# Layer 1's attention weights are prepared by GpSimd inside layer 0's pipeline

## What was changed

GpSimd's work on the weights is cut into three functions. Layer 0 calls them at its head as before. For layer 1 they are called in steps 12, 15 and 18 of layer 0's pipeline, and ScalarE's value terms of layer 1 in step 16. In layer 1 GpSimd begins with the value forms; its wait for the image norm's shift is gone.

```diff
@@ -784,28 +784,27 @@
             gp.wait_ge(S["consts_loaded"], 16)
             gp.wait_ge(S["params_loaded"], 80)
             nc.gpsimd.memset(sb[:, MT:MT + 128], 0.0).then_inc(S["zeroed"], 1)
-            for L in range(NL):
-                gp.wait_ge(S["weights_loaded"], 80 * (L + 1))
-
-
+
+            def combine_weights():
 
                 for j, op in ((0, add), (1, sub)):
                     o = VW + NQ * j
                     tt(sb[0:32, o:o + 64], sb[0:32, o:o + 64], sb[0:32, VF + 64 * j:VF + 64 * j + 64], op)
                     last = nc.gpsimd.tensor_scalar(sb[0:32, o:o + 64], sb[0:32, o:o + 64], 0.5, None, mult)
                 last.then_inc(S["v_summed"], 1)
-
-                q, k = QK, QK + 2 * NA
                 for j in range(4):
                     o, p = QK + NA * j, QKF + 32 * j
                     tt(sb[0:64, o:o + 32], sb[0:64, o:o + 32], sb[0:64, p:p + 32], add if j % 2 == 0 else sub)
                     ts(sb[0:64, o:o + 32], sb[0:64, o:o + 32], 0.5, None, mult)
-                kh = [[32, KJ], [1, 32]]
-                for o, p in ((q, P_QS), (k, P_KS)):
+
+            kh, fa = [[32, KJ], [1, 32]], [[96, KJ], [1, 32]]
+
+            def score_products(L):
+
+                n = NA
+                qr, qi, kr, ki = QK, QK + n, QK + 2 * n, QK + 3 * n
+                for o, p in ((qr, P_QS), (kr, P_KS)):
                     tt(at(o, kh), at(o, kh), at(PR + L * PROW + p, [[0, KJ], [1, 32]]), add)
-                n = NA
-                fa = [[96, KJ], [1, 32]]
-                qr, qi, kr, ki = q, q + n, k, k + n
                 tt(sb[:, QT:QT + n], sb[:, qr:qr + n], sb[:, kr:kr + n], mult)
                 tt(sb[:, QT + n:QT + 2 * n], sb[:, qi:qi + n], sb[:, ki:ki + n], mult)
                 tt(at(AF + 32, fa), at(QT, kh), at(QT + n, kh), add)
@@ -813,17 +812,26 @@
                 tt(sb[:, QT + n:QT + 2 * n], sb[:, qi:qi + n], sb[:, kr:kr + n], mult)
                 tt(at(AF + 64, fa), at(QT + n, kh), at(QT, kh), sub)
 
+            def score_forms():
+
                 ts(at(AF + 96 + 32, [[96, KJ - 1], [1, 64]]), at(AF + 96 + 32, [[96, KJ - 1], [1, 64]]), 128.0, None, mult)
                 ts(sb[:, AF + 32:AF + 96], sb[:, AF + 32:AF + 96], cst(C_MASK, 1), 64.0, mult, mult)
                 nc.gpsimd.tensor_tensor(at(AF, fa), at(AF + 32, fa), at(AF + 64, fa), sub).then_inc(S["a_form"], 1)
 
+            gp.wait_ge(S["weights_loaded"], 80)
+            for L in range(NL):
+
+
+
+                if L == 0:
+                    combine_weights()
+                    score_products(L)
+                    score_forms()
 
                 n = NQ
                 gp.wait_ge(S["v_terms"], L + 1)
                 if L == 0:
                     gp.wait_ge(S["t_ready"], 1)
-                else:
-                    gp.wait_ge(S["shift_ready"], L + 1)
                 vr, vi, pr, pi = VW, VW + n, PW, PW + n
                 tmp, fr, fi = BF, BF + n, BF + 2 * n
                 col = lambda o: sb[:, o:o + n]
@@ -891,6 +899,13 @@
                     for kind, k in powers(i):
                         if kind == "again":
                             power(L, kind, k)
+                    if L == 0 and i == AHEAD + 9:
+                        gp.wait_ge(S["weights_loaded"], 160)
+                        combine_weights()
+                    if L == 0 and i == AHEAD + 12:
+                        score_products(1)
+                    if L == 0 and i == AHEAD + 15:
+                        score_forms()
                     if second_round(i - 1) is not None:
 
                         q = second_round(i - 1)
@@ -917,6 +932,16 @@
             def load_table(function):
 
                 nc.scalar.activation(sb[:, SPARE:SPARE + 1], sb[:, EPSC:EPSC + 1], function)
+
+            def value_terms(L):
+
+                act.wait_ge(S["v_summed"], L + 1)
+                n = NQ
+                w_v, w_p = sb[:, VP + 2 * L:VP + 2 * L + 1], sb[:, VP + 2 * L + 1:VP + 2 * L + 2]
+                nc.scalar.activation(sb[:, BF:BF + n], sb[:, VW:VW + n], ACT.Copy, scale=w_p).then_inc(S["vp_ready"], 1)
+                nc.scalar.activation(sb[:, BF + 2 * n:BF + 3 * n], sb[:, PW:PW + n], ACT.Identity, bias=w_p)
+                act.wait_ge(S["vp_ready"], L + 1)
+                nc.scalar.activation(sb[:, VW:VW + n], sb[:, VW:VW + n], ACT.Identity, bias=w_v).then_inc(S["v_terms"], 1)
 
             act.wait_ge(S["eps_set"], 1)
             load_table(ACT.Sqrt)
@@ -942,13 +967,7 @@
 
                     act.wait_ge(S["params_loaded"], 80)
                     nc.scalar.activation(sb[0:96, SEL:SEL + 512].bitcast(bf16), sb[0:96, SELF:SELF + 1024], ACT.Copy).then_inc(S["sel_cast"], 1)
-                act.wait_ge(S["v_summed"], L + 1)
-                n = NQ
-                w_v, w_p = sb[:, VP + 2 * L:VP + 2 * L + 1], sb[:, VP + 2 * L + 1:VP + 2 * L + 2]
-                nc.scalar.activation(sb[:, BF:BF + n], sb[:, VW:VW + n], ACT.Copy, scale=w_p).then_inc(S["vp_ready"], 1)
-                nc.scalar.activation(sb[:, BF + 2 * n:BF + 3 * n], sb[:, PW:PW + n], ACT.Identity, bias=w_p)
-                act.wait_ge(S["vp_ready"], L + 1)
-                nc.scalar.activation(sb[:, VW:VW + n], sb[:, VW:VW + n], ACT.Identity, bias=w_v).then_inc(S["v_terms"], 1)
+                    value_terms(0)
 
 
                 act_std(act, 32)
@@ -1003,6 +1022,8 @@
                     last.then_inc(S["acc_used"], 1)
                 rows_copy(KP_COUNT[L] - 1)
                 for i in range(STEPS):
+                    if L == 0 and i == AHEAD + 13:
+                        value_terms(1)
                     if 0 <= i - AHEAD - 3 < NM:
                         k = L * NM + i - AHEAD - 3
                         act.wait_ge(S["zc_psum"], k + 1)
```

## The computation

```python
def _fno_layer(x, conv_w, skip_w, oh, ow, inner_norm=False, act=False):
    skip = _fourier_resize(jnp.einsum('bixy,oi->boxy', x, skip_w), oh, ow)
    xf = _spectral_conv(x, conv_w, oh, ow)      # rfft2, product on low modes, irfft2
    ...
xn = _inorm(xa, norm1_w, norm1_b)
k = _fno_layer(xn, Kcw, Ksw, Hs, Ws)
q = _fno_layer(xn, Qcw, Qsw, Hs, Ws)
v = _fno_layer(xn, Vcw, Vsw, H, W)
scores = jnp.einsum('bntk,bnsk->bnts', qf, kf) / np.sqrt(Hs * Ws)
p_attn = jax.nn.softmax(scores, axis=-1)
av = jnp.einsum('bnts,bnsk->bntk', p_attn, vf)
p = _fno_layer(av, Pcw, Psw, H, W)
a = _inorm(p + xa, attn_w, attn_b)
m = _fno_layer(_inorm(a, ...), m0cw, m0sw, H, W, inner_norm=True, act=True)
m = _fno_layer(m, m1cw, m1sw, H, W, inner_norm=True, act=False)
x = x + _inorm(m, ...) + a
```

## The kernel as it stood

| what | value |
|---|---|
| time, median of 3 runs (lowest to highest) | 816.88 us (801.87 to 861.17) |
| profiled execution, its time | 800.23 us |
| span of its slowest core | 798.4 us |
| spans of the 8 cores | 779.4 to 798.4 us |
| PE busy | 631.8 us (79%) |
| DVE busy | 543.4 us (68%) |
| POOL busy | 325.8 us (41%) |
| ACT busy | 249.7 us (31%) |
| chain that ended last, by engine | PE 55%, DVE 26%, POOL 5%, ACT 3% |

### One profiled run, no edit

The page is one execution under the profiler, slowest core; times in us unless marked ns, Lnnn a source line. Parts: engine busy times, 40 slices in busy tenths (PEclk is TensorE's granted clock), DMA queues, the critical chain, the costliest instruction groups (busy, mean ns, idle before and its releaser), DMA issues.

```text
span 798.4 us, 22924 instructions; the slowest of 8 cores (779.4 to 798.4 us)
## 1 busy us (share of the span) xinstructions
PE 631.8 (79%) x9432; PEld 459.4 (58%) x9432; DVE 543.4 (68%) x1610; ACT 249.7 (31%) x625; POOL 325.8 (41%) x482
## 2 busy tenths in 40 slices
PE   1648499989899866695999898975129999887997
PEld 1634265559788756544555697765102333577984
DVE  3579779966756979897999677798672333444550
ACT  0511202222446556220122235656302222411210
POOL 3508549962743465563699547445100000100000
PEclk9969789999958657797999999995558999989996
DMA  8266411112000000882111045300079996285001
GB/s 196 87 142 79 98 41 51 51 54 63 5 3 5 4 13 1 166 118 56 31 53 50 14 110 136 83 2 0 0 173 250 209 207 106 53 165 113 13 13 30
DMA packets 114170, 60.74 MB, mean 76 GB/s; under 512 B 61126, under 2 KB 104753, under 8 KB 113937
## 3 DMA queue, kind: packets, MB, share of 16 engines
q1 hardware_dynamic: 111762, 58.17, 35.4%
q10 hardware_dynamic: 2304, 1.10, 0.6%
HBM read 47.56 MB, written 8.72 MB: 70 GB/s over the span
## 4 chain that ended last, share of the span: by engine, by line
PE 55%; DVE 26%; POOL 5%; DMA 4%; ACT 3%; issue 3%; SPq 3%; ACTq 1%; DVEq 0%; POOLq 0%
PE bank L1279 6%; PE bank L1245 5%; PE bank L1499 4%; PE bank L1481 4%; DVE low_columns L513 3%; PE bank L1396 3%; PE bank L1223 3%; DVE low_columns L462 2%; PE bank L1258 2%; PE bank L1364 2%; DMA x_tiles<-scratch_x 2%; POOL low_columns L875 2%; PE bank L1308 2%; PE bank L1411 2%; PE bank L1416 2%
## 5 line engine op out<-in xcount | busy, mean ns | idle before, releaser
L863 POOL TENSOR_TENSOR columns<-columns 128x128 f32<-128x128 f32 (+1 forms) x264 | 119.1, 452 | 49.0 <-DVE columns L1640 47.3
L1640 DVE TENSOR_TENSOR columns<-bank,columns 128x384 f32<-128x384 f32 (+1 forms) x264 | 124.2, 542 | 8.1 <-PE bank L1245 7.7
L756 POOL TENSOR_TENSOR columns<-columns 128x132 f32<-128x132 f32 (+4 forms) x70 | 50.1, 716 | 119.4 <-DVE columns L1690 83.1
L875 POOL TENSOR_TENSOR low_columns<-low_columns 128x8 f32<-128x8 f32 (+1 forms) x32 | 64.8, 2028 | 14.2 <-DVE low_columns L399 12.4
L1245 PE MATMUL bank<-columns,low_columns 96*128 96x384 bf16 (+1 forms) x264 | 60.9, 332 | 4.8 <-DVE columns L1640 1.6
L1036 ACT ACTIVATE columns<-bank,low_columns 128x128 f32<-128x128 f32 x128 | 48.0, 455 | 36.1 <-PE bank L1364 22.8
L1279 PE MATMUL bank<-columns 128*32 128x128 f32 (+1 forms) x1584 | 56.9, 277 | 2.2 <-POOL columns L863 1.8
L913 POOL MEMSET columns<- 128x4160 f32 x1 | 3.6, 3567 | 124.5 <-DVE low_columns L1871 124.5
L363 PE MATMUL bank<-low_columns 128*128 128x8 f32 (+2 forms) x72 | 15.1, 330 | 44.8 <-DVE low_columns L513 29.3
L1588 DVE TENSOR_TENSOR columns<-columns,bank 128x1024 f32<-128x1024 f32 x42 | 48.0, 1212 | 2.6 <-PE bank L1204 2.5
L1279 PEld LDWEIGHTS bank<-columns 128*32 128x32 f32 x1584 | 40.0, 110 | 15.8 <-ACT columns L1001 10.8
(11 more groups left out here) (225 smaller groups left out, 1375.7 us busy)
## 6 DMA issues: line engine op xcount, KB each, us to landing
x_tiles<-scratch_x SPq DMA_DIRECT2D x28, 268.0 KB, 8.4
columns<-in_w3r SPq DMA_DIRECT2D x14, 520.0 KB, 5.5
columns<-in_w3i SPq DMA_DIRECT2D x14, 520.0 KB, 7.4
columns<-scratch_xb SPq DMA_DIRECT2D x32, 192.0 KB
scratch_xn<-columns SPq DMA_DIRECT2D x8, 512.0 KB, 6.0
columns<-scratch_xn SPq DMA_DIRECT2D x8, 512.0 KB, 10.6
x_tiles<-scratch_x SPq DMA_DIRECT2D x32, 67.0 KB, 5.7
low_columns<-in_x SPq DMA_DIRECT2D x4, 512.0 KB, 7.4
```

What stands on the lines that cost most here:

```text
L756: link(nc.gpsimd.tensor_tensor(o, a, b_, op), gp, "pool")
L863: nc.gpsimd.tensor_tensor(form(1), form(0), form(1), add).then_inc(S["comb_ready"], 1)
L875: nc.gpsimd.tensor_tensor(r, r, at(ROOT, [[0, n]]), ALU.pow).then_inc(S["rstd_ready"], 1)
L1640: v.tensor_tensor(sb[:, o:o + n], bank[(0, 1, 2, 7)[c % 4]][:, 0:n], sb[:, x:x + n], mult).then_inc(S["bx_ready"], 1)
```

## Expected

The prediction took DVE and PE to bound the head of layer 1. Its terms, +5 +1.5 -3.6, made about 3 us slower on a profiled 800.23 us; with runs spreading upward it forecast 806 us, range 797 to 820.

## Measured

Change in run time: +2.7%.

The change made the kernel slower: 820.86 us median of 4 runs (819.02 to 825.30). Before stood at 813.43 us median of 4 runs, the three of above and one more. The ratio is 1.0268, 95% interval 1.0227 to 1.0310, about 21 us. It leaves out executions in which the cores of one die ran at a lower granted clock than the others, which is why it is larger than the ratio of the two medians.

What follows compares the result with a forecast made beforehand.

Steps and rivals of the forecast that it cites:

- Slower, by about 3 us, within 2%: Whole kernel: about 3 us slower on a profiled 800.23 us; chances within 2% 0.88, slower by more 0.08, faster 0.04.
- New collisions of the value forms at their new place: Beside layer 0's last sums and the group norm: the value forms moved there cost 1 to 2 us of new collisions.
- The head of layer 1 freed of collisions: Head of layer 1: with POOL idle, three small DVE operations (L385, L386, L1558) lose about 3.6 us, all on the chain.
- A stall at step 16 of 4 us on the chain: Layer 0's pipeline: eight products, about 7 us, go ahead of step 16's power and delay the sum PE wants by 4 us.
- 1 us for the other two parts: Layer 0's pipeline: the other two parts of the weight work fit idle time but hold up DVE for about 1 us.
- The value terms on ScalarE hide in the stall: Layer 0's pipeline: layer 1's value terms on ACT hide in the same stall as the products, the 4 us at step 16.
- What uses the forms waits for the transforms anyway: Head of layer 1: taking 15 us from POOL frees almost nothing directly; value forms are only finished some 20 us too early.

## Afterwards

### Why the prediction was wrong

The main cause of the 2.7% is double: about half is DVE waiting for GpSimd at the border of the layers, about half is layer 0's pipeline waiting for GpSimd's weight work. With the value forms held until the image norm was written, and the pipeline's parts left in, the kernel took 1.0136 of before (1.0088 to 1.0184). With the weight work left out and the early value forms left in it took 1.0129 (1.0007 to 1.0251). With both taken away it took 0.9983 (0.9925 to 1.0042). Three steps of the prediction failed: the collisions at the new place were far too small, the pipeline's stall was too small, and most of the 3.6 us saved at the head was not on the chain.

- **Slower, by about 3 us, within 2%: the direction was right, the size was not.** The measured loss is about 21 us, 2.7%. Within 2% was given 0.88 and slower 0.08.
- **New collisions of the value forms at their new place, estimated at 1 to 2 us: this is the term that failed most.** The stretch between layer 0's last power and layer 1's first statistics went from 4.2 to 13.1 us, on every core. Beside it GpSimd now works on products of 1.4 to 1.7 us each. Eight DVE operations of the stretch wait: 1.36 us and 1.25 us for operations on eight columns that take 0.23 when GpSimd is idle, 4.27 us for three scalings that then take 0.86, and 5.54 us for three sums that then take 1.90. The prediction had worked out that an operation waits for a GpSimd operation of 1.4 us. It did not count how many DVE operations stand in the new stretch, one behind the other: eight of them wait, and eight times some 1.1 us makes the 8.9 us. That it is a wait for one operation and no lower rate was shown by cutting GpSimd's operations in half: its work lasted as long and longer, and the stretch took 8.2 us and not 13.1. The Trainium skill, SBUF — State Buffer, section "SBUF: two separate sides", states the same of the ports that VectorE and GpSimd share: a GpSimd operation, or a VectorE operation with two SBUF inputs or in a 2-port mode, holds the shared pair for its whole length, and the other engine is blocked until it ends. The trace agrees, with 1.36 us for an operation of 0.23.
- **The head of layer 1 freed of collisions, 3.6 us on the chain: the three operations did shrink by 3.6 us, but only one of them was on the chain.** The first two, 2.4 us of the 3.6, make the input of a variance matmul on PE (L369). That matmul stands behind 64 others, which take 3.4 to 3.5 us before and after, so it started 3.0 to 3.2 us behind DVE's first subtraction before and 2.9 to 3.2 us after, and DVE's reciprocal waited 3.37 us where it had waited 1.07. The third operation, 1.46 us become 0.24, was on the chain. From the first statistics to the first products of the projection the eight cores took 81.7 us in the mean and not 82.7. The slowest core saved 2.8 us from its first statistics to its last eight score products (367.49 - 317.80 = 49.7 us against 354.26 - 301.72 = 52.5); four others, granted 0.63 to 0.64 of the clock in the stretch to the first score products and not 0.75, had saved nothing there.
- **A stall at step 16 of 4 us on the chain, and 1 us for the other two parts: right in kind, and too small.** From GpSimd's first to its last sum, the pipeline went from 69.8 to 76.3 us in the mean of eight cores, 6.5 us. But more of the cores had been at half the clock before, and on cores with like granted clock up to step 12 it went from 66.0 to between 75.5 and 76.3 us, or from 69.1 to 77.3: 8 to 10 us, and not 5. Step 15 to 16 went from 3.2 or 3.7 us to 10.5. The eight products took 7.8 us; one of them took 1.76 us beside DVE's operations and the others 0.8. PE waited 3.05 us in one piece. With the products left out the pipeline was 5.7 to 6.7 us shorter on cores of like clock, and not 4. Of this, 4.5 to 5.4 us is the stalled step. Another 1.2 us lies in the three steps behind it, of which the prediction says nothing: with the products in, all eight cores were granted 0.50 of the clock in step 17 to 18, and with them left out all had 1.00. Leaving out the two other parts as well took another 0.9 us off a core that was at 0.50 ahead of step 12, and 2.0 to 3.8 us off cores at 1.00, against the 1 us of the prediction. They were called a fit for idle time. The combination of the weights was not: it took 6.5 us on GpSimd in a gap of 6 us that exists only on cores at the half clock. On cores at the full clock the step took 4.0 us before and 7.2 to 7.5 after; on the one core that was at the half clock just ahead of it, it took 6.7 us, as such cores had before.
- **The value terms on ScalarE hide in the stall: right.** With them put back, in a kernel without the stall, the pipeline was 0.8 us shorter, and the kernel was the same (1.0018 against 0.9983, with intervals that overlap).
- **What uses the forms waits for the transforms anyway: right.** GpSimd finished the forms at 317.2 us on the slowest core and waited 35 us for DVE, until 352.6 us, before it used them; some 20 us had been predicted.

Some 3 us of the difference in the traces lie in layer 1's projection and pipeline, and what ties them to the change is not shown. The projection to the first sum took 81.5 us on six of eight cores before and on one of eight after, 85.3 us on the others. The last part of it on the slowest cores, before:

```profile
core 4: us, PE busy (x) PEld busy (x) DVE busy (x) ACT busy (x) POOL busy (x), PEclk, DMA share, GB/s
451.80:466.40 14.60, 12.72 (x177) 11.32 (x178) 6.89 (x24) 4.71 (x12) 0.14 (x2) 1.00 0.16 36
```

and after:

```profile
core 6: us, PE busy (x) PEld busy (x) DVE busy (x) ACT busy (x) POOL busy (x), PEclk, DMA share, GB/s
465.70:482.80 17.10, 15.39 (x177) 14.04 (x178) 6.78 (x24) 4.61 (x12) 0.04 (x2) 0.80 0.14 32
```

The same 177 records of matmuls took 14.60 us at 1.00 of the clock and 17.10 us at 0.80. The longer time stands on 51 of the 56 cores of the seven profiled executions of changed kernels, and on two of eight before, of which one execution was profiled. The kernel with both losses taken away had 85.2 us on all eight cores and was not slower than before, but its head was 2.3 us shorter. So these 3 us may belong to the changed kernel's loss beside its two main parts. What decides on which core they fall stays open.

### What to carry to other kernels

Where GpSimd's work is moved, list the DVE operations that will stand beside it and count the sums and scalings that have all operands in SBUF: each can wait for one whole GpSimd operation, and here a chain with eight of them cost eight waits. The statistics were a good neighbour here, 6.29 us beside GpSimd's products and 6.28 us without. If the work must run beside sums and scalings, operations of half the size halve the waits. Before a wait that goes away is booked as a gain, look at what else the next operation needs: here PE's 64 matmuls ended later, and 2.4 us of DVE's time bought nothing. Work given to an in-order engine inside a pipeline delays whatever the same engine does next for the pipeline, so it must be shorter than the gap on the fastest cores, not on the slowest one, which the page shows. And before the means of eight cores are compared, compare cores with like granted clock.

### What was not expected of the hardware

The gap in the pipeline into which the first part went was 7.0 us from sum to sum on three cores, 6.7 us on two and 4.0 us on three others, in one execution of one kernel. Between 229 and 241 us one of the former (core 4) was granted 0.50 of the full clock (1.2 and not 2.4 GHz), one of the latter (core 5) 1.00. The slowest core, which the page shows, was one of the former. In the same execution the pipeline took from 66.0 to 74.2 us on the eight cores, a wider spread than most of the effects that were looked for.
